# Gate work spread over three engines and a new slot table in an attention and feed-forward kernel

### What is the reference?

```python
def _layernorm(x, axis=-1, eps=1e-05): ...          # no scale, no shift
# x: (8, 512, 256); 16 heads; F = 1024, E = 8 experts, R = 4
x = x + _layernorm(attn(_layernorm(x)))
x = x + _layernorm(ffn(_layernorm(x)))

def attn(x):
    q, k, v = split((x @ w_in.T + b_in).reshape(b, l, h, -1), 3)
    att = softmax(einsum('blhd,bmhd->blmh', q, k) * scale, axis=2)
    opt = einsum('blmh,blhd->blhd', att, v)          # each row of att is summed: the softmax sums to one
    return opt @ w_out.T + b_out

def ffn(x):
    top1 = argmax(softmax(x @ gate_W.T + gate_b))    # one of 8 experts per row
    base = x @ wi_W.T + wi_b
    for i in range(8):
        inter = relu(base + (x @ lora_A[i].T) @ lora_B[i].T)
        out += (top1 == i) * (inter @ wo_W.T + wo_b)
```

### Which lines change?

- The gate's chain of small operations was on VectorE, in slots 24 to 27, but for one exp. Now ScalarE copies the logits out of PSUM (`logits`), VectorE does the ten steps up to the expert's one-hot mask in slots 26 to 28, and GpSimd does the masking (`mask`), with the two copies into `ms` merged in one.
- The feed-forward statistics are taken in two halves (slots 24 and 29), and GpSimd applies that norm one iteration later, ahead of the attention norm. A fifth buffer for the input and residual `xb` goes with it.
- The slot tables move: all of f1 of a batch now lies in slots 0 to 12 of the second batch after it, f2 in 17 to 26, q and k one slot earlier, the values in 27 to 30, the masked transpose in 31; VectorE's statistics of the sum are taken after slot 16 and no longer before slot 15.
- Behind the last pair, f2 of the batch before the last is laid between the steps of the last batch's gate.

```diff
-XB = 4
+XB = 5
 PAIRS = 32
 NS = 5
-GATE_STEPS = 16
+GATE_STEPS, MASK_STEPS = 10, 4
 CONSTS, LATE = 12, 22
 BV, BO, BW = slice(0, 256), slice(256, 512), slice(512, 768)
...
-                slot(0), f1(b - 2, 3)
-                slot(1), f1(b - 2, 4)
-                slot(2), f1(b - 2, 5)
+                slot(0), f1(b - 2, 0)
+                slot(1), f1(b - 2, 1)
+                slot(2), f1(b - 2, 2)
                 slot(3), o_t(b - 1, 0), o_t(b - 1, 1)
-                slot(4), f1(b - 2, 6)
+                slot(4), f1(b - 2, 3)
                 slot(5), project(b - 1, 0)
                 slot(6), project(b - 1, 1)
                 slot(7), project(b - 1, 2)
                 slot(8), project(b - 1, 3), x_t(b + 1, 0)
-                slot(9), x_t(b + 1, 1), f1(b - 2, 7)
-                slot(10), f2(b - 2, 0, 0)
-                slot(11), f2(b - 2, 0, 1)
-                slot(12), f2(b - 2, 1, 0)
-                slot(13), f2(b - 2, 1, 1)
-                slot(14), q_k(b + 1, 0)
-                slot(15), q_k(b + 1, 1)
-                slot(16), q_k(b + 1, 2)
-                slot(17), q_k(b + 1, 3)
+                slot(9), x_t(b + 1, 1), f1(b - 2, 4)
+                slot(10), f1(b - 2, 5)
+                slot(11), f1(b - 2, 6)
+                slot(12), f1(b - 2, 7)
+                slot(13), q_k(b + 1, 0)
+                slot(14), q_k(b + 1, 1)
+                slot(15), q_k(b + 1, 2)
+                slot(16), q_k(b + 1, 3)
+                slot(17), f2(b - 2, 0, 0)
                 slot(18), y_t(b - 1, 0), y_t(b - 1, 1)
-                slot(19), f2(b - 2, 2, 0)
-                slot(20), f2(b - 2, 2, 1)
+                slot(19), f2(b - 2, 0, 1)
+                slot(20), f2(b - 2, 1, 0)
                 slot(21), gate(b - 1)
-                slot(22), f2(b - 2, 3, 0)
-                slot(23), f2(b - 2, 3, 1), gate_t(b - 1)
-                slot(24), value(b + 1, 0)
-                slot(25), value(b + 1, 1)
-                slot(26), value(b + 1, 2)
-                slot(27), value(b + 1, 3)
-                slot(28), masked_t(b - 1)
-                slot(29), f1(b - 1, 0)
-                slot(30), f1(b - 1, 1)
-                slot(31), f1(b - 1, 2)
+                slot(22), f2(b - 2, 1, 1)
+                slot(23), gate_t(b - 1), f2(b - 2, 2, 0)
+                slot(24), f2(b - 2, 2, 1)
+                slot(25), f2(b - 2, 3, 0)
+                slot(26), f2(b - 2, 3, 1)
+                slot(27), value(b + 1, 0)
+                slot(28), value(b + 1, 1)
+                slot(29), value(b + 1, 2)
+                slot(30), value(b + 1, 3)
+                slot(31), masked_t(b - 1)
             b = B - 1
-            for f in range(3, 8):
+            for i in range(NS):
+                held[len(banks)] = (exped, 2 * PAIRS * B)
+                banks.append(ps[i])
+            for f in range(4):
                 f1(b - 1, f)
-            for bank in ps:
-                held[len(banks)] = (exped, 2 * PAIRS * B)
-                banks.append(bank)
             o_t(b, 0), o_t(b, 1)
+            for f in range(4, 8):
+                f1(b - 1, f)
             for t in ALL:
                 project(b, t)
-            for t in range(NT):
-                f2(b - 1, t, 0), f2(b - 1, t, 1)
+            f2(b - 1, 0, 0), f2(b - 1, 0, 1), f2(b - 1, 1, 0), f2(b - 1, 1, 1)
             y_t(b, 0), y_t(b, 1)
-            gate(b), gate_t(b), masked_t(b)
+            f2(b - 1, 2, 0)
+            gate(b)
+            f2(b - 1, 2, 1)
+            gate_t(b)
+            f2(b - 1, 3, 0), f2(b - 1, 3, 1)
+            masked_t(b)
             for f in range(8):
                 f1(b, f)
-            for t in range(NT):
+            for t in ALL:
                 f2(b, t, 0), f2(b, t, 1)
...
+            def logits(b):
+                if here(b):
+                    e.wait_ge(gs_ps, b + 1)
+                    if b:
+                        e.wait_ge(masked, MASK_STEPS * b)
+                    e.activation(flat(gs[:]), bank_of["gs", b][:, 0:160], ACT.Copy).then_inc(logits_here, 1)
+
             def gate_exp(b):
                 if here(b):
-                    e.wait_ge(gated, GATE_STEPS * b + 3)
+                    e.wait_ge(gated, GATE_STEPS * b + 2)
                     e.activation(g8[:, 1], g8[:, 0], ACT.Exp).then_inc(gate_exped, 1)
...
-                slot(0), f1(b - 2, 2)
-                slot(1), f1(b - 2, 3)
-                slot(2), f1(b - 2, 4)
-                slot(3), f1(b - 2, 5)
+                slot(0), masked_t(b - 2)
+                slot(1), f1(b - 2, 0)
+                slot(2), f1(b - 2, 1)
+                slot(3), f1(b - 2, 2)
                 slot(4), o_t(b - 1, 0), o_t(b - 1, 1)
-                slot(5), f1(b - 2, 6)
+                slot(5), f1(b - 2, 3)
                 slot(6)
                 slot(7), project(b - 1, 0)
                 slot(8)
                 slot(9), project(b - 1, 1), x_t(b + 1, 0)
-                slot(10), x_t(b + 1, 1), f1(b - 2, 7)
-                slot(11)
-                slot(12)
-                slot(13)
-                slot(14), f2(b - 2, 0)
-                slot(15), q_k(b + 1, 0)
-                slot(16), q_k(b + 1, 1)
-                slot(17), q_k(b + 1, 2)
-                slot(18), q_k(b + 1, 3)
+                slot(10), x_t(b + 1, 1), f1(b - 2, 4)
+                slot(11), f1(b - 2, 5)
+                slot(12), f1(b - 2, 6)
+                slot(13), f1(b - 2, 7)
+                slot(14), q_k(b + 1, 0)
+                slot(15), q_k(b + 1, 1)
+                slot(16), q_k(b + 1, 2)
+                slot(17), q_k(b + 1, 3)
+                slot(18)
                 slot(19), y_t(b - 1, 0), y_t(b - 1, 1)
                 slot(20)
                 slot(21)
                 slot(22), gate(b - 1)
-                slot(23)
-                slot(24), f2(b - 2, 1)
-                slot(25), gate_exp(b - 1)
+                slot(23), f2(b - 2, 0)
+                slot(24)
+                slot(25), logits(b - 1)
+                slot(26), gate_exp(b - 1)
+                slot(27), f2(b - 2, 1)
+                slot(28)
                 if b == 0:
                     e.wait_ge(late, 16)
-                slot(26), value(b + 1, 0)
-                slot(27)
-                slot(28), value(b + 1, 1)
-                slot(29), masked_t(b - 1)
-                slot(30), f1(b - 1, 0)
-                slot(31), f1(b - 1, 1)
+                slot(29), value(b + 1, 0)
+                slot(30)
+                slot(31), value(b + 1, 1)
             b = B - 1
-            for f in range(2, 8):
+            masked_t(b - 1)
+            for f in range(4):
                 f1(b - 1, f)
             o_t(b, 0), o_t(b, 1)
+            for f in range(4, 8):
+                f1(b - 1, f)
             project(b, 0), project(b, 1)
-            f2(b - 1, 0), f2(b - 1, 1)
+            f2(b - 1, 0)
             y_t(b, 0), y_t(b, 1)
-            gate(b), gate_exp(b), masked_t(b)
+            gate(b), logits(b), gate_exp(b)
+            f2(b - 1, 1)
+            masked_t(b)
...
-                    e.wait_ge(gs_ps, b + 1)
-                    e.tensor_copy(flat(gs[:]), bank_of["gs", b][:, 0:160]).then_inc(gated, 1)
+                    e.wait_ge(logits_here, b + 1)
+                    e.tensor_reduce(g1[:, 0, :], lg, AX_X, ALU.max).then_inc(gated, 1)
                     e.wait_ge(gated, n + 1)
-                    e.tensor_reduce(g1[:, 0, :], lg, AX_X, ALU.max).then_inc(gated, 1)
-                    e.wait_ge(gated, n + 2)
                     e.tensor_tensor(g8[:, 0], lg, wide(0), ALU.subtract).then_inc(gated, 1)
...
+                    e.tensor_tensor(g8[:, 2], g8[:, 1], wide(2), ALU.mult).then_inc(gated, 1)
                     e.wait_ge(gated, n + 5)
-                    e.tensor_tensor(g8[:, 2], g8[:, 1], wide(2), ALU.mult).then_inc(gated, 1)
+                    e.tensor_reduce(g1[:, 3, :], g8[:, 2], AX_X, ALU.max).then_inc(gated, 1)
                     e.wait_ge(gated, n + 6)
-                    e.tensor_reduce(g1[:, 3, :], g8[:, 2], AX_X, ALU.max).then_inc(gated, 1)
+                    e.tensor_tensor(g8[:, 3], g8[:, 2], wide(3), ALU.is_equal).then_inc(gated, 1)
...
-                    e.tensor_tensor(g8[:, 3], g8[:, 2], wide(3), ALU.is_equal).then_inc(gated, 1)
+                    e.tensor_tensor(g8[:, 4], g8[:, 3], w8[:], ALU.mult).then_inc(gated, 1)
                     e.wait_ge(gated, n + 8)
-                    e.tensor_tensor(g8[:, 4], g8[:, 3], w8[:], ALU.mult).then_inc(gated, 1)
+                    e.tensor_reduce(g1[:, 4, :], g8[:, 4], AX_X, ALU.max).then_inc(gated, 1)
                     e.wait_ge(gated, n + 9)
-                    e.tensor_reduce(g1[:, 4, :], g8[:, 4], AX_X, ALU.max).then_inc(gated, 1)
-                    e.wait_ge(gated, n + 10)
+                    if b:
+                        e.wait_ge(masked, MASK_STEPS * b)
                     e.tensor_tensor(g8[:, 5], g8[:, 4], wide(4), ALU.is_equal).then_inc(gated, 1)
...
```

(92 more changed lines are left out.)

### Where does the old version spend its time?

The page is one execution under the profiler, slowest core; times in us unless marked ns, Lnnn a source line. Parts: engine busy times, 40 slices in busy tenths (PEclk is TensorE's granted clock), DMA queues, the critical chain, the costliest instruction groups (busy, mean ns, idle before and its releaser), DMA issues.

```text
span 616.3 us, 8501 instructions
## 1 busy us (share of the span) xinstructions
PE 533.7 (87%) x2640; PEld 422.0 (68%) x2640; DVE 500.1 (81%) x1073; ACT 466.0 (76%) x1241; POOL 199.6 (32%) x353
## 2 busy tenths in 40 slices
PE   0779898989999799979999799979997998799495
PEld 0635556657788678767788678867876786479384
DVE  6578989987988798987988898899898888845433
ACT  0369999978989698977988798989897989741220
POOL 4917013501260434213440526043422342233401
PEclk9956878778999799998999899999999998799798
DMA  6195342052205141325205150506131420010100
GB/s 245 29 242 133 92 113 70 7 131 69 69 0 138 34 129 44 84 55 137 69 2 138 62 144 1 126 13 170 36 94 44 103 70 2 0 34 1 36 1 34
DMA packets 21813, 46.17 MB, mean 75 GB/s; under 512 B 4901, under 2 KB 13221, under 8 KB 21128
## 3 DMA queue, kind: packets, MB, share of 16 engines
q1 hardware_dynamic: 21768, 45.63, 28.1%
HBM read 7.85 MB, written 4.19 MB: 20 GB/s over the span
## 4 chain that ended last, share of the span: by engine, by line
PE 44%; DVE 32%; ACT 20%; issue 2%; POOL 1%; SPq 1%; DMA 0%; POOLq 0%; DVEq 0%; ACTq 0%
PE pu L148 25%; DVE nmax L481 16%; ACT ps L352 14%; PE ps L163 9%; DVE st L511 5%; PE ps L148 4%; ACT qk L366 2%; DVE inter L507 2%; PE pu L254 2%; DVE mv L516 1%; DVE xnT L485 1%; ACT inter L408 1%; DVE qk L495 1%; PE pu L168 1%; ACT yT L388 1%
## 5 line engine op out<-in xcount | busy, mean ns | idle before, releaser
L352 ACT ACTIVATE ps<-ps,nmax 128x512 f32<-128x512 f32 x512 | 341.4, 679 | 34.9 <-DVE nmax L481 34.5
L481 DVE TENSOR_REDUCE nmax<-ps 128x1 f32<-128x512 f32 x512 | 320.4, 681 | 29.0 <-PE ps L163 28.8
L163 PE MATMUL ps<-stack 128*128 128x512 f32 x512 | 205.2, 469 | 42.0 <-ACT ps L352 35.2
L163 PEld LDWEIGHTS ps<-stack 128*128 128x128 f32 x512 | 100.7, 207 | 95.7 <-ACT ps L352 76.0
L352 ACT ACTIVATION_READ_ACCUMULATOR ps<-ps,nmax 128x1 f32 x512 | 115.3, 225 | 0.0
L711 POOL TENSOR_SCALAR nmr<-mv 128x4 f32<-128x4 f32 (+1 forms) x35 | 8.4, 240 | 316.2 <-DVE mv L516 316.1
L148 PE MATMUL pu<-yT,wi_r 128*128 128x512 f32 x354 | 99.9, 421 | 4.8 <-DVE inter L507 4.8
L148 PEld LDWEIGHTS pu<-wo_r,inter 128*128 128x128 f32 x624 | 80.1, 188 | 10.6 <-DVE inter L507 4.2
L148 PEld LDWEIGHTS pu<-yT,wi_r 128*128 128x128 f32 x354 | 71.5, 204 | 22.6 <-DVE inter L507 6.3
L148 PE MATMUL pu<-wo_r,inter 128*128 128x256 f32 x624 | 83.3, 283 | 2.9 <-DVE inter L507 1.6
L507 DVE SCALAR_TENSOR_TENSOR inter<-pu,inter 128x512 fp32r<-128x512 f32 x59 | 40.5, 686 | 28.0 <-ACT inter L408 27.3
(11 more groups left out here) (115 smaller groups left out, 574.8 us busy)
## 6 DMA issues: line engine op xcount, KB each, us to landing
stack<-qk SPq DMA_DIRECT2D x256, 128.0 KB, 2.6
xb<-in_x SPq DMA_DIRECT2D x8, 512.0 KB, 3.9
out_y<-xb SPq DMA_DIRECT2D x7, 512.0 KB, 3.0
xb<-in_wo SPq DMA_DIRECT2D x1, 1024.0 KB, 6.7
vo<-in_wi SPq DMA_DIRECT2D x2, 512.0 KB, 6.2
oT<-in_wqk SPq DMA_DIRECT2D x1, 512.0 KB, 4.4
out_y<-xb SPq DMA_DIRECT2D x2, 256.0 KB, 2.1
y<-in_lora SPq DMA_DIRECT2D x1, 384.0 KB
```

The source lines that it names most:

```text
L163: e.matmul(ps[i % NS][:], st[:, 1 - p, c, t * 128:(t + 1) * 128], st[:, 2, c, :], start=True, stop=True).then_inc(scored, 1)
L352: e.activation(ps[i % NS][:], ps[i % NS][:], ACT.Exp, bias=nmax[:, i % 8:i % 8 + 1], accum_out=ssum[:, b % 2, t, h:h + 1]).then_inc(exped, 1)
L481: e.tensor_reduce(nmax[:, i % 8:i % 8 + 1], ps[i % NS][:], AX_X, ALU.max, negate=True).then_inc(maxed, 1)
```

### What were the times without the change?

| | |
|---|---|
| measured time, median of 3 runs | 613.37 us (607.74 to 617.05) |
| profiled execution | 618.11 us, span 616.3 us |
| TensorE matmul busy | 533.7 us, 87% |
| VectorE busy | 500.1 us, 81% |
| ScalarE busy | 466.0 us, 76% |
| GpSimd busy | 199.6 us, 32% |
| chain that ended last | PE 44%, DVE 32%, ACT 20% |
| mean granted TensorE clock | 0.917 |

### What happened to the run time?

Faster: a run takes 3.1% less time than it did.

The kernel after takes 596.18 us (median of 4 runs, 594.08 to 597.78), the kernel before 615.21 us (median of 4 runs). The ratio is 0.9692, with a 95% interval of 0.9659 to 0.9725: 3.1% faster. The profiled execution spans 593.9 us against 616.3.

A forecast was written before the change was run, and what follows sets the result against it. No single engine was taken to bound the steady stretch; TensorE, VectorE and ScalarE are coupled by the pairs. 613.4 - 12 (six full batches) + 1.5 (mask and masked transpose) = 603 us, range 592 to 613 us.

The forecast's parts named there:

- The steady stretch: Steady batches: about 1.5 us of work leaves VectorE; gain 2 to 2.5 us a batch, net about 2.
- the lump: Gate: VectorE runs its last steps between two maxima, and ScalarE then stands 1.78 us before an exp.
- The size of the sum: Six full batches: net about 2 us gained in each, -12 us together.
- The later norm of the sum: Before the transposes: statistics about 4 us later, slack 2.2 us; TensorE may wait nearly 2 us, mostly hidden by score banks.
- The end: After the steady batches: hardly any gain; slower GpSimd mask and later masked transpose add 1 to 2 us.
- The chain from the last projection to the last norm: At the end, over VectorE and GpSimd: 11.7 us; matmuls that filled it move, so idle time only moves.
- The way to the other side: Late norm stops TensorE 2 us or more every batch, masked transpose waits for GpSimd: all gain lost, 616 us.

### Why was the prediction right, and what it missed?

**The main cause.** In the last eight slots of a batch VectorE had the end of the gate and the whole feed-forward statistics between its maxima: 3.2 and 2.9 us from one slot's maximum to the next, where the two slots behind take 1.2 us each. Each of the two is a lump. ScalarE stood for the maximum, and TensorE for a score bank, 1.6 and 1.7 us in every steady batch. The change takes 1.3 us a batch off VectorE (10.8 us of the whole) and halves the statistics, and a steady batch falls from 65.2 to 62.9 us. With the gate on three engines, the statistics in halves, the feed-forward norm one iteration later and the fifth buffer, and the old slot table kept, the kernel took 596.16 us, the same as the whole change (596.18). So these four parts suffice, and beside them the new table adds nothing that can be measured.

**The time, forecast as 603 us in a range of 592 to 613:** it came out 7 us lower, inside the range. "Within 2%" had the larger chance (0.51) and "faster by over 2%", which came true, the smaller (0.42); the forecast gain was 10 us and the measured one is 19.

**The steady stretch, forecast as 2 us net a batch:** right. It was put at 2 to 2.5 us of gain less a small loss; the traces show 2.3 us where the clock is full in both. The interplay of three coupled engines was the right reading: VectorE was busy for only 9 tenths of the window, and yet taking 1.3 us off it gave more than 1.3. The gate was named as the lump; that the statistics behind it stop the other engines for as long was not worked out. With the gate alone put on three engines, in its old slots, a batch took 64.3 us, so that 0.9 of the 2.3 us came with it.

**The size of the sum, 12 us for six batches:** too small; the medians differ by 19 us and the spans by 22.4. A term that was put at nothing is the clock. In batches 2 to 4 of the profiled execution TensorE's granted clock fell to half during the second of the two stands, for 17 us in all, and these batches took 67.0, 67.6 and 67.6 us. The page before shows the dips among its 40 slices of the clock (0.7, 0.8 and 0.8 in the 14th, 19th and 23rd, among slices of 0.9), and the prediction did not read them. With nothing but extra products put where TensorE stood idle, these batches took 65.3, 65.2 and 65.2 us and the kernel 612.33 us, a ratio of 0.9936 to the kernel before. By the trace the gain is 2.3 us in each of batches 2 to 6, which is 11.5; 3.5 in batch 1; 1.0 in batch 0; 0.3 behind; and the remaining 6.2 us in batches 2 to 4, where the clock had fallen. In the medians the clock's share is smaller: the extra products gave 3.5 us there, and most executions of the kernel before had a higher mean clock (0.928 to 0.930) than the profiled one (0.917). The clock also goes with TensorE's 13.9 us less of busy time: it is at half for 33 us less in the kernel after, 17 of them in batches 2 to 4 and 10 in batch 1. The same stands in batches 5 and 6 were not followed by a fall, so they make it possible and not certain. "The default state is throttled, and activity releases the throttle", the Trainium skill says of it (TensorE: Matmul & The Clock Gate, "What's actually happening"). The kernel with the extra products agrees: with nothing added but work for TensorE the granted clock stayed at 1.00 through the steady part.

**The later norm of the sum, forecast to stop TensorE for nearly 2 us a batch, mostly hidden:** right in kind, and smaller. The transposes of the normalized sum wait for GpSimd for 1.3 us in a steady batch, and by slot 24 both kernels are nearly level (49.15 and 49.33 us into the batch).

**The end, forecast as 1 to 2 us longer:** missed; it did not get longer. From the last batch's first maximum to the end it took 137.8 us before and 137.5 after: the last batch's pairs took 61.0 us and not 59.9, and what lies behind its last maximum 76.5 us and not 77.8. The chain from the last projection to the last norm, which was to stay, takes 11.7 us before and after (536.75 to 548.4). With the old table and all the rest of the change the whole is 135.1 us, 57.3 among the pairs and 77.8 behind them. So what the new table gains in the steady part it loses among the last batch's pairs, while what lies behind them is 1.3 us shorter with the new order; why these pairs take longer is not shown.

**The way to the other side,** that the later norm of the sum and the masking on GpSimd give all back, did not come about. GpSimd's masking is slower than VectorE's, 0.41 against 0.29 us for the product and 0.46 against 0.29 for the difference, but it runs beside the maxima. The Trainium skill has GpSimd "~2× slower for 2-input ops" (GPSIMD Engine Reference, section 4.1 Engine selection); here the factor is 1.4 to 1.6, and the measurement decides.

**What the prediction did not price** is the fifth buffer for the input, with the feed-forward norm one iteration later, which makes the halves possible. With the engines split and the statistics halved, but four buffers and the early norm, the kernel took 609.51 us, 5.5 us more than with the engines alone (604.06): the norm and the store came later, the load into the same buffer could not be issued before the store had landed, and VectorE waited 2.12 us for the input. TensorE then stood for 3.1 to 3.5 us in batches 4 to 6, and the clock fell to half in each of them. The fifth buffer, the later norm and the change's order of stores and loads, put in together, turned that into 596.16.

**The parts do not add up.** The engines alone give 11.8 us; the new table with the buffer and the later feed-forward norm, and both lumps on VectorE, gives 14.6; the same with the gate spread over slots and the statistics in halves, but the gate on VectorE, 12.1; the whole gives 19. So most of the gain can be had with both lumps left in place, too: in that kernel TensorE has products of the second feed-forward layer to do over the first lump. Each of the three already ends all or all but one of the falls of the clock in the steady part, and these can be gained only once.

### What carries over to other kernels?

Where engines are coupled by a ring of buffers, look at the longest time between two releases by each engine, not at busy shares: a lump of 3 us before slots of 1.2 us costs all engines, and it can be cured by splitting it or by moving it to an idle engine, and eased by laying the other engine's heavy work over it. Check in the granted clock whether a short stand of TensorE is paid for twice; a few useless products in the gap are a cheap test. And when statistics or norms are moved later, follow the buffer behind them through its store to the next load.

### What was not expected of the hardware?

- During the second of two stands of 1.6 and 1.7 us, 1.2 us apart, the granted clock fell to half in batches 2 to 4, and did not in 5 and 6. A batch lost up to 2.4 us by it.
- More TensorE work made the kernel faster: 210 matmuls and their 210 weight loads more in the profile, and 615.87 us became 612.33.
- From issue to landing the 512 KB store took 3.0 us and the load of an input 4.0 us in the kernel with four buffers and halved statistics, so a buffer that is used again at once is away for 7 us, the length of more than three slots.
